# Row numbers copied by GpSimd, and the second block's up products moved into the seam of a state-space and mixture-of-experts kernel

**Trace summary.** How to read it: one execution, slowest core, us unless ns; L and a number is a source line. 1 busy time by engine, 2 the same in 40 slices (tenths; PEclk the granted TensorE clock), 3 DMA queues, 4 the chain that set the end, 5 groups by cost and what they waited for, 6 DMA issues and landing times.

```text
span 1557.5 us, 23188 instructions
## 1 busy us (share of the span) xinstructions
PE 1194.2 (77%) x7363; PEld 733.2 (47%) x7363; DVE 1091.9 (70%) x1790; ACT 730.5 (47%) x1202; POOL 757.7 (49%) x383
## 2 busy tenths in 40 slices
PE   6677767776776766799899888888677677668765
PEld 2222223122222315677677666766456556546554
DVE  3989999999999993777725556656546546645643
ACT  6445545635563533322214555555445545545542
POOL 2656755765677661126523556654434434434433
PEclk8889889998989897899999999999889888878978
DMA  3400401230150202334636788888856766775763
GB/s 135 182 16 36 187 20 70 108 122 29 41 207 36 97 0 89 97 62 62 159 37 152 191 220 216 230 211 204 231 185 188 221 197 182 208 216 166 223 180 48
DMA packets 56567, 212.60 MB, mean 137 GB/s; under 512 B 7728, under 2 KB 7856, under 8 KB 45504
## 3 DMA queue, kind: packets, MB, share of 16 engines
q1 hardware_dynamic: 33920, 160.53, 28.4%
q0 software_dynamic: 22304, 49.82, 19.0%
q10 hardware_dynamic: 288, 1.57, 0.2%
HBM read 173.62 MB, written 38.27 MB: 136 GB/s over the span
## 4 chain that ended last, share of the span: by engine, by line
PE 30%; DMA 21%; DVE 20%; issue 18%; POOL 5%; ACT 3%; DVEq 1%; POOLq 0%; ACTq 0%; SPq 0%
DMA xg<-rows_dram,source 12%; PE py L1071 11%; DVE dA L1212 11%; PE pu L1058 10%; DMA out<-yb,dest 8%; POOL out L663 4%; DVE hc L1221 4%; PE tp L1080 3%; PE yp L1004 3%; DVE ring L1167 2%; POOL xg L650 1%; DVE stat L1139 1%; PE pp L934 1%; PE pr L1117 1%; ACT sz L718 1%
## 5 line engine op out<-in xcount | busy, mean ns | idle before, releaser
L1058 PE MATMUL pu<-xT,up_hl 128*128 128x256 f16 (+3 forms) x4608 | 454.1, 260 | 17.5 <-DVE a L1297 9.3
L1058 PEld LDWEIGHTS pu<-xT,up_hl 128*128 128x128 f16 (+1 forms) x4608 | 416.0, 107 | 64.0 <-issue 15.7
L1004 PE MATMUL yp<-hc,ident 128*128 128x512 f32 x512 | 312.6, 713 | 154.2 <-DVE hc L1221 153.9
L584 POOL TENSOR_TENSOR dBu<-ring,Bb 128x1024 f32<-128x1024 f32 x128 | 301.1, 2354 | 187.6 <-DVE dA L1212 185.2
L663 POOL DMA_INDIRECT out<-yb,dest x111 | 243.7, 2195 | 187.9 <-DVE yb L1316 88.2
L650 POOL DMA_INDIRECT xg<-rows_dram,source x79 | 161.2, 2041 | 354.5 <-DVE source L1309 306.1
L1212 DVE TENSOR_TENSOR_SCAN dA<-dA,dBu 128x512 f32<-128x512 f32 x256 | 310.3, 1218 | 32.9 <-ACT dA L778 32.7
L1004 PEld LDWEIGHTS yp<-hc,ident 128*128 128x128 f32 x512 | 87.7, 209 | 361.6 <-DVE hc L1221 347.0
L1316 DVE TENSOR_SCALAR yb<-py,meta 128x512 f32<-128x512 f32 x111 | 83.0, 750 | 248.9 <-PE py L1071 247.4
L1071 PE MATMUL py<-dn_hl,a_hl 128*128 128x512 f16 (+1 forms) x999 | 251.1, 408 | 0.0
L778 ACT ACTIVATE dA<-ring,negA 128x512 f32<-128x512 f32 x256 | 171.6, 686 | 152.5 <-DVE hc L1221 152.1
(11 more groups left out here) (175 smaller groups left out, 810.7 us busy)
## 6 DMA issues: line engine op xcount, KB each, us to landing
up_raw<-in_upT SPq DMA_DIRECT2D x50, 1408.0 KB, 8.9
dn_raw<-in_downA SPq DMA_DIRECT2D x50, 512.0 KB, 5.1
Bb<-bc_dram SPq DMA_DIRECT2D x16, 1024.0 KB, 4.6
Cb<-bc_dram SPq DMA_DIRECT2D x16, 1024.0 KB, 5.7
dn_raw<-in_downB SPq DMA_DIRECT2D x50, 192.0 KB, 5.6
out<-xs SPq DMA_DIRECT2D x16, 256.0 KB, 2.0
rows_dram<-row SPq DMA_DIRECT2D x16, 256.0 KB, 2.0
xg<-rows_dram SPq DMA_DIRECT2D x8, 512.0 KB, 4.2
```

Source lines behind the costliest of these rows:

```text
L584: pool.tensor_tensor(dBu[:, s, :, :], src, Bb[:, bass.ds(q * 4 + 2 * s, 2), :], ALU.mult).then_inc(dbu_ready, 1)
L1004: pe.matmul(yp[n % 2][:], ident[:], hc[:, r, :], start=False, stop=False, skip_group_check=True).then_inc(sum_done, 1)
L1058: mm = pe.matmul(pu[c][0:m, half * TB:half * TB + b.w], up_hl[:, b.s, w, k, half * I + at:half * I + at + m], xT[:, b.x, v * KT + k, 0:b.w ...
```

**Starting point.**

- median of 3 runs: 1554.54 us (1551.92 to 1562.37)
- profiled execution: time, span: 1559.22 us, 1557.5 us
- busy share PE, DVE, ACT, POOL: 77%, 70%, 47%, 49%
- a shared block (chain of waits, 710.42 to 734.82, 2 blocks): 12.2 us
- a large gathered block (chain of waits, transposes at 912.01 to 998.54, 6 blocks): 14.4 us
- a pair (transposes at 1100.60 to 1513.61, 14 pairs): 29.5 us
- POOL idle before gathers, of that on VectorE's `source`: 354.5 us, 306.1 us

**Reference program.**

```python
x = x + ssm(ctx, layernorm(x))        # 4 batches x 512 tokens x 512 channels, 16 states
h = layernorm(x).reshape(2048, 512)
scores = softmax(h @ gate_w.T)        # 16 experts in 4 groups
# the best 2 groups, then the best 4 experts in them; weights normalised to sum 1
for e in range(16):
    g, u = split(h @ expert_up_w[e].T)            # 352 + 352
    out += cw[:, e:e+1] * ((silu(g) * u) @ expert_down_w[e].T)
g, u = split(h @ shared_up_w.T)                   # 704 + 704, for every token
out += (silu(g) * u) @ shared_down_w.T
x = x + out
```

**Change tried.** GpSimd copies the row numbers of a block itself, just ahead of its gather; VectorE's copy is gone. At the seam the 16-bit identity is made at the start of the kernel instead of after the scan, the second block's weights are loaded before the last batch's rows are stored and its up weights are split between the last batch's steps, the first block's activations are formed ahead of these steps, and the second block's up products stand in three parts among the last batch's transposes and gate products.

```diff
@@ gpsimd, gather(b)
+                if isinstance(b.n, int) and b.n == NSB:
+                    pool.wait_ge(slots_ready, 1)
                 pool.wait_ge(tr_done, b.q - b.bt_prev)
+                pool.tensor_copy(source[:, b.s, 0:b.bt], tok_of[:, bass.ds(b.m - BT * NSB, b.bt)]).then_inc(source_ok, 1)
                 pool.wait_ge(source_ok, b.n - (NSB - 1))
@@ vector
-            def point(b):
-                dve.wait_ge(tr_done, b.q - b.bt_prev)
-                dve.tensor_copy(source[:, b.s, 0:b.bt], tok_of[:, bass.ds(b.m - BT * NSB, b.bt)]).then_inc(source_ok, 1)
             def turn(cur, nxt, after):
-                if after is not None and after.routed:
-                    point(after)
@@ gpsimd, at the start (before: behind the scan, counted in route_const)
+            pool.memset(ident16[:], 0.0).then_inc(ident16_ok, 1)
+            pool.wait_ge(ident16_ok, 1)
+            pool.affine_select(out=ident16[:], ...).then_inc(ident16_ok, 1)
@@ sync, at the seam
             scan_over(sp)
+            load_up(blk(1), E + 1)
             store_x2(NB - 1)
+            load_dn(blk(1), E + 1)
             load_xg(blk(2))
             for c in range(LC):
                 store_row(LC * (NB - 1) + c, c % 2)
-            load_up(blk(1), E + 1)
-            load_dn(blk(1), E + 1)
@@ scalar, at the seam
             hi_dn(blk(0))
+            silu(blk(0), 0)
+            high(NB - 1, 0, 2)
+            hi_a(blk(0), 0)
+            for c in range(1, NC):
+                silu(blk(0), c)
+                hi_a(blk(0), c)
             for c in range(LC):
-                high(NB - 1, c, 2)
+                if c < KT // 2:
+                    hi_up(blk(1), 2 * c)
+                    hi_up(blk(1), 2 * c + 1)
                 copy_xnT(NB - 1, c, 2)
+                if c + 1 < LC:
+                    high(NB - 1, c + 1, 2)
             act.wait_ge(shifted, 1)
             act.activation(r_exp[:], r_exp[:], ACT.Exp).then_inc(exp_ready, 1)
-            for k in range(KT):
-                hi_up(blk(1), k)
-            for c in range(NC):
-                silu(blk(0), c)
-                hi_a(blk(0), c)
@@ tensor
-                if nxt:
+                if nxt and not (isinstance(nxt.n, int) and nxt.n == 1):
                     up(nxt)
...
-            pe.wait_ge(route_const, 2)
+            pe.wait_ge(ident16_ok, 2)
             turn_xg(blk(0))
             up(blk(0))
             for c in range(LC):
                 turn_xn(NB - 1, c, 2)
+                if c >= 2:
+                    up(blk(1), range(c - 2, c - 1))
                 if c:
                     gate(NB - 1, c - 1, 2)
+            up(blk(1), range(LC - 2, NC))
             gate(NB - 1, LC - 1, 2)
@@ vector, at the seam
+            for c in range(NC):
+                gate_up(blk(0), c)
+                lo_a(blk(0), c)
             for c in range(LC):
                 low(NB - 1, c, 2)
+                if c < KT // 2:
+                    lo_up(blk(1), 2 * c)
+                    lo_up(blk(1), 2 * c + 1)
             keep_logits(NB - 1, yp[1])
...
             lo_dn(blk(0))
-            for k in range(KT):
-                lo_up(blk(1), k)
-            for c in range(NC):
-                gate_up(blk(0), c)
-                lo_a(blk(0), c)
```

More of the change, by code:

```diff
@@ L120, in build @@
         ident = sb("ident", [P, P])
+        ident16 = sb("ident16", [P, P], F16)
         xp_w = sb("xp_w", [P, ET, DR + 2 * DS])
@@ L190, in build @@
         source = sb("source", [P, 2, BT], U32)
-        ident16 = sb("ident16", [P, P], F16)
         zero_row = sb("zero_row", [P, H])
@@ L271, in build @@
         ident_ok = sem("ident_ok")
+        ident16_ok = sem("ident16_ok")
         pool_const = sem("pool_const")
@@ L350, in build @@
         add_turns = sem("add_turns")
-        ROUTE_CONST = 14 + MAXT % 2
+        ROUTE_CONST = 12 + MAXT % 2
         ROWS_STORED = (16 * (NT - LC // 2), 16 * (LC // 2))
@@ L557, in _ @@
                                pattern=[[-1, P]], channel_multiplier=1).then_inc(ident_ok, 1)
+            pool.memset(ident16[:], 0.0).then_inc(ident16_ok, 1)
+            pool.wait_ge(ident16_ok, 1)
+            pool.affine_select(out=ident16[:], in_=ident16[:], compare_op=ALU.not_equal, fill=1.0, base=0,
+                               pattern=[[-1, P]], channel_multiplier=1).then_inc(ident16_ok, 1)
             def power(n):
@@ L606, in _ @@
             scan_over(pool)
[L608 to L611, removed]
             pool.memset(meta[:, 0:BT * NSB, 0].bitcast(F32), 1.0 / WS).then_inc(meta_ok, 1)
@@ L626, in _ @@
             pool.memset(keep[:, :, 0:1], 0.0).then_inc(route_const, 1)
-            pool.wait_ge(route_const, 9)
+            pool.wait_ge(route_const, 7)
             pool.affine_select(out=before[:], in_=before[:], compare_op=ALU.is_gt, fill=0.0, base=0,
@@ L1048, in _, with up @@
                     scan(b, e)
-            def up(b):
+            def up(b, chunks=range(NC)):
                 pe.wait_ge(up_lo, b.wn * KT + KT)
                 pe.wait_ge(xT_ready, b.q + b.bt)
-                for c, (at, m) in enumerate(IC):
+                for c in chunks:
+                    at, m = IC[c]
                     wait(pe, a_ok, b.n * NC + (c + 1 - NC))
@@ L1106, in turn_and_rank @@
                     pe.wait_ge(mask_ready, 1)
-                    pe.wait_ge(route_const, 10)
+                    pe.wait_ge(route_const, 8)
                     flat = picked[:].rearrange("p t e -> p (t e)")
```

**After the run.** The kernel now needs 10.6% less time.

| | before | after |
|---|---|---|
| median | 1556.79 us (1551.92 to 1562.37, 4 runs) | 1392.39 us (1388.2 to 1393.17, 4 runs) |
| ratio, 95% interval | | 0.8937 (0.89 to 0.8975): 164 us faster |
| span of the profiled execution | 1557.5 us | 1386.5 us |
| busy share PE, DVE, ACT, POOL | 77%, 70%, 47%, 49% | 84%, 78%, 53%, 54% |

The two spans can be cut at the start of the transposes of the same block, read from the timeline: block 16 is the first gathered one, block 30 the first of the pairs.

What follows compares the result with a forecast made beforehand. Gathers held by VectorE's copy idled TensorE; once freed, DMA engines near a 0.9 share were to set 23 us a pair. Terms summed to 150 us, less 10 us for contention: 1415 us predicted, range 1375 to 1465.

Steps and rivals of the forecast that it cites:

- The mechanism: Every gather is held by VectorE's copy behind the previous block's weighing; copied on GpSimd, the large gather goes 8 us earlier.
- The sum of the terms: Gains from pairs, large blocks, first gather and seam: 150 us, less 10 us for contention.
- The pairs: Last stretch, 17 pairs of a 256-token and a 128-token block: 29.5 us falls to 23 us each, 110 us gained.
- The large blocks: The 14 large blocks before the pairs: 14.4 us each falls to perhaps 13.4, 14 us gained.
- the first gather: Gap near 831 to 848 us: the first gather goes out a turn earlier, some 10 us gained.
- The seam: Second block's up products, loaded and split earlier, done by about 622 instead of 641: some 15 us gained.
- The way to slower: Gathers queued directly behind adds lengthen both landings by 8 us; a pair exceeds 29.5 us: 1575 us; slower, chance 0.02.
- contention: Whole kernel: 10 us taken off the 150 us sum of gains.

**Why the prediction was right, and where its terms were off.**

**The mechanism was right.** The forecast was that gathers, freed from VectorE's copy behind the weighing of the previous block, go out earlier and take away TensorE's idle time; 1415 us was forecast and 1392.4 us measured, inside the range of 1375 to 1465. The main cause is the place of the copy in the order of the engines, not the engine that makes it. With the copy on GpSimd as the only change the kernel took 1396.3 us, against 1556.6 us. With the copy left on VectorE but made at the start of the turn before, it took 1386.3 us (1554.4 us for the kernel before on that chip); with it on GpSimd but held until VectorE had weighed the previous block, 1562.5 us. A first attempt that moved VectorE's copy to the end of the turn before gave only 1469.4 us, because GpSimd still waited some 6.8 us for it ahead of nearly every large gather of the pairs.

The sum of the terms was 140 us, and 164 us came: the pairs and the large blocks were put too low, and a seam that was put too high hid 10 us of that.

**The pairs: 110 us forecast, 131 us measured.** Two steps were mis-sized. The forecast let the DMA engines set 23 us a pair, at a share near 0.9. They went to 0.94, and a pair took 21.3 us. And it took TensorE's work as fixed, at 20.2 us, read from 100 us of the pairs; over 15 pairs it was 21.5 us, and it shrank to 19.8 us. Behind the 7.62 us of idle time shown in the rows before, the transposes ran 1.89 us at a granted clock of 0.50 (1.2 GHz); where they don't wait they take 1.06 us at 1.00 (2.4 GHz), and over 15 pairs the granted clock rose from 0.85 to 0.98. About 1.7 of the 8.2 us of a pair, by estimate 29 us over the 17 pairs, are this; the other 6.5 us are TensorE's idle time. The Trainium skill, page "TensorE: Matmul & The Clock Gate", Part 1, says that the clock is gated by how busy the engine has recently been; the rows agree.

**The large blocks: 14 us forecast, and 10 us at the first gather; 34.6 us measured for both.** The forecast let the DMA engines, 0.84 busy before, hold a block at 13.4 us. They did not: a block takes 12.65 us, with TensorE busy all the time and the DMA share at 0.92 (900 to 1000 us). The forecast also started from 14.4 us, read from six of these blocks; over all 14 it was 15.1 us. At the first gather only 2.7 us came: from the transposes of the first gathered block to those of the second it was 15.4 us before and is 12.65 us now.

**What holds a pair now is mostly adds that wait for each other, under the DMA load; the load costs about 1.4 us a pair.** In the changed kernel, from 1050 to 1300 us, 59.7% of the chain of waits is adds landing and 9.1% gathers landing; in the pairs before, from 1100 to 1500 us, it was 18.8% and 27.8%. With half of the up weights of the gathered experts left out the kernel took 1366.0 us and a pair 19.9 us. GpSimd's idle time for earlier adds fell from 64.0 us to 8.8 us over 15 pairs, and TensorE's for gathered rows from 18.9 us to 2.8 us; gathers landed in 4.5 us instead of 8.0 us, adds in 7.6 us instead of 7.9 us. Which of the two landings freed the pairs was not separated. The Trainium skill, page "DMA: Bandwidth & Descriptors", section "Issuing engines are not separate DMA queues", says that DMAs of all issuing engines end up on the same 16 DMA engines; the run agrees: SyncE's loads were halved, and GpSimd's gathers got shorter.

**The seam: 15 us forecast, 5 us measured** (4.8 us with the seam as the only change). The step that failed was to read the gain from the end of the second block's up products. They do end 19 us earlier, at 621.9 instead of 641.3. But VectorE's first routing step, and behind it the split of the second block's down weights, had run under these products and now stand in the open: the second block's activations wait on VectorE behind them until 632.52, ScalarE's copy of the third block's transposed rows waits behind those until 635.77, and TensorE is idle 7.97 us ahead of the third block's products. These start 8.5 us earlier than before, and run slower behind the idle time: 9.68 us at a granted clock of 0.82, where the same product takes 8.02 us before. This is read from the timeline and the chain of waits; no run moved the routing step.

**The way to slower came at a far lower price.** Gathers directly behind adds were to lengthen both landings by 8 us, so that adds, which wait for each other, set the pair at over 29.5 us. In the pairs gathers land in 8.0 us (7.9 before) and adds in 7.9 us (6.9 before). The adds do wait for each other now, 64.0 us over 15 pairs, but the pair came to 21.3 us. The 10 us taken off the forecast for contention were not needed.

**What stays open.** GpSimd's copy and the pause behind it stand between the adds and the gather, 2.9 us in the row pair shown (1206.77 to 1209.64), which the forecast left out. It put the large gather 4.3 us behind the start of the up products (1408 - 1403.66); in the rows after it goes out 6.8 us behind. With the copy on VectorE at the start of the turn before, a pair took 20.9 us, against 21.5 us with the copy on GpSimd alone, and the kernel 0.8907 of the time before against 0.8954, about 7 us less. That fits, but the two intervals of the ratios nearly touch (0.8891 to 0.8924, 0.8927 to 0.8981), and it was not tested by itself.

**What to carry to other kernels.**

An engine that issues transfers in program order is held by its slowest small input: look at what stands ahead of a transfer's address copy on the engine that makes it, not at the copy's 0.16 us. Before crediting another engine, move the same instruction earlier on the old one; here the place was worth all, and a place that was only half early enough gave half. Work that is moved forward uncovers what used to run under it, so read a gain at the next engine's next start, not at the end of the moved work. And when a wait is gone, follow the chain of waits again: here landing gathers had the largest part of it before, and landing adds have it after.

**What the runs showed of the hardware.**

The record of GpSimd's copy of one or two numbers per partition was 0.185 us long (median of 48) where GpSimd had been waiting ahead of it, and 1.55 us (median of 48) in the changed kernel, where it mostly stood right behind an indirect DMA. At 0.185 us the 48 copies would take 8.9 us, so most of the 80.8 us under this copy on the page after is probably not the copy's own work. The issue of a gather went the other way, from 2.04 us on average before to 1.25 us after, and with VectorE copying at the end of the turn before it was 1.10 us, at the start of it 1.53 us. What makes these records long or short was not tested.

The DMA engines gave 277 GB/s over 320 us of the pairs at a share of 0.94, against 201 GB/s at 0.69 before, with median landings of gathers nearly unchanged (7.9 us before, 8.0 us after). With half of the up weights they gave 225 GB/s at 0.86, and gathers landed in 4.5 us. So in these runs the mean share does not tell how long a gather takes to land.
